# Who multiplies by C and who builds the bands of B: moving work between GpSimd and VectorE in a selective scan

**Trace summary.** How to read it: one execution, slowest core, us unless ns; L and a number is a source line. 1 busy time by engine, 2 the same in 40 slices (tenths; PEclk the granted TensorE clock), 3 DMA queues, 4 the chain that set the end, 5 groups by cost and what they waited for, 6 DMA issues and landing times.

```text
span 597.7 us, 14139 instructions
## 1 busy us (share of the span) xinstructions
PE 496.3 (83%) x4712; PEld 362.8 (61%) x4713; DVE 446.4 (75%) x1060; ACT 328.3 (55%) x804; POOL 367.5 (61%) x332
## 2 busy tenths in 40 slices
PE   2779988969999989889789999607779999999980
PEld 1633444646666656656456766405457799999980
DVE  7736647989999999999998253665857776666664
ACT  2556687945797868778523444216745534444430
POOL 3415873768888979888895577531176524555450
PEclk9999998779999989999999999958879899999995
DMA  7899404050340404223332546689111212222106
GB/s 205 162 253 305 130 1 146 2 212 3 143 141 4 158 6 153 72 88 144 117 104 75 177 146 185 187 279 387 45 56 46 61 43 64 58 56 55 51 18 211
DMA packets 58596, 70.96 MB, mean 119 GB/s; under 512 B 9391, under 2 KB 45830, under 8 KB 55600
## 3 DMA queue, kind: packets, MB, share of 16 engines
q1 hardware_dynamic: 53152, 58.49, 31.0%
q0 software_dynamic: 5392, 11.76, 7.5%
HBM read 50.03 MB, written 21.25 MB: 119 GB/s over the span
## 4 chain that ended last, share of the span: by engine, by line
PE 45%; DVE 34%; issue 8%; ACT 5%; POOL 3%; DMA 3%; SPq 1%; DVEq 0%; POOLq 0%; ACTq 0%
DVE arena L547 17%; PE banks L1548 8%; PE banks L1535 7%; PE banks L1324 5%; PE banks L1197 4%; DVE arena L505 4%; PE banks L1261 4%; PE banks L1111 2%; PE banks L1121 2%; DVE bn L349 2%; PE banks L1390 2%; PE banks L1289 1%; POOL arena L1977 1%; DVE hbuf L728 1%; PE banks L1265 1%
## 5 line engine op out<-in xcount | busy, mean ns | idle before, releaser
L547 DVE TENSOR_TENSOR_SCAN arena<-banks,arena 128x256 f32<-128x256 f32 x256 | 155.1, 665 | 2.0 <-PE banks L1111 2.0
L1977 POOL TENSOR_TENSOR arena<-arena,bd 128x512 f32<-128x512 f32 x94 | 125.8, 1346 | 38.0 <-DVE arena L547 36.4
L1658 ACT ACTIVATE arena<-delta,nega 128x256 f32<-128x256 f32 x256 | 109.9, 497 | 45.2 <-PE banks L1121 37.4
L2068 POOL DMA_INDIRECT pair_rows<-w1b,xnT x48 | 49.6, 1033 | 58.6 <-DVE w1b L810 51.6
L1548 PE MATMUL banks<-arena,hbuf 128*128 x384 | 54.8, 286 | 0.7 <-issue 0.3
L1535 PE MATMUL banks<-xsT,xm 128*128 128x128 f32 x384 | 51.1, 276 | 0.8 <-DVE acc L784 0.8
L1111 PE MATMUL banks<-xnT,xnw 44*128 44x172 f32 x384 | 39.9, 343 | 13.9 <-DVE arena L547 12.9
L1548 PEld LDWEIGHTS banks<-arena,hbuf 128*128 128x128 f32 x384 | 46.5, 191 | 3.5 <-issue 2.0
L1535 PEld LDWEIGHTS banks<-xsT,xm 128*128 128x128 f32 x384 | 46.6, 192 | 1.3 <-DVE acc L784 1.0
L1111 PE MATMUL banks<-hbuf,xnw 44*128 44x172 f32 x384 | 37.7, 329 | 10.3 <-DVE arena L547 10.3
L1111 PEld LDWEIGHTS banks<-xnT,xnw 44*128 44x128 f32 x384 | 31.2, 201 | 22.9 <-issue 13.4
(11 more groups left out here) (298 smaller groups left out, 1044.0 us busy)
## 6 DMA issues: line engine op xcount, KB each, us to landing
bd<-c_rows SPq DMA_DIRECT2D x16, 1024.0 KB, 5.8
expert_rows<-blank SPq DMA_DIRECT2D x8, 1024.0 KB, 9.8
xnT<-expert_rows SPq DMA_DIRECT2D x4, 1024.0 KB, 5.3
bd<-in_w SPq DMA_DIRECT2D x4, 1024.0 KB, 12.7
arena<-in_w SPq DMA_DIRECT2D x4, 1024.0 KB, 13.6
slots_in<-blank POOLq DMA_DIRECT2D x1, 3120.0 KB
xnT<-slots_in SPq DMA_DIRECT2D x48, 65.0 KB, 1.8
xnw<-expert_rows SPq DMA_DIRECT2D x3, 1024.0 KB, 6.4
```

Source lines behind the costliest of these rows:

```text
L547: m = V.tensor_tensor_scan(ring[:, s, r, :], dw_view(s)[:, 2 * (s % 2) + r, :], ring[:, s, r, :], 0.0, ALU.add, ALU.mult)
L1658: m = nc.scalar.activation(ring[:, s, r, :], delta[:, half(s), bass.ds(b * L, L)], ACT.Exp, scale=negs[:, half(s), n:n + 1])
L1977: nc.gpsimd.tensor_tensor(ring[:, s, :, :], ring[:, s, :, :], c_view(par, s), ALU.mult).then_inc(S["z_pool"], 1)
L2068: nc.gpsimd.indirect_dma_start(out=yd, out_offset=bass.IndirectOffsetOnAxis(ap=xs[:, u, P:P + 1].bitcast(I32), axis=0), in_=ys[:, u % 4, : ...
```

**Old kernel.**

| | us |
|---|---|
| median of 3 runs (lowest, highest) | 602.16 (600.04, 602.37) |
| the profiled execution's own time | 599.52 |
| its span (first to last instruction) | 597.7 |
| DVE's first scan, last product of the scan stage (start) | 101.3, 316.8 |
| DVE busy in the span | 446.4 (75%) |
| POOL busy in the span | 367.5 (61%) |
| PE busy in the span | 496.3 (83%) |

**Task.**

```python
Bm = pp[..., D:D + N]
Cm = pp[..., D + N:]
A_bar = jnp.exp(dA)                                  # dA = delta * A
B_bar = (A_bar - 1.0) / dA * (delta[..., None] * Bm[:, :, None, :])
U = X_main[..., None] * B_bar
H = Ab_t * H + U_t                                   # for each token t
y_t = jnp.einsum('bn,bdn->bd', C_t, H)
```

**Modification.** Products: in batches 0 to 6 POOL makes all sixteen, and in batch 7 DVE has steps 5, 10 and 15. Bands: from batch 1 on DVE builds all four quarters of the next batch's bands behind steps 12 to 15, reading B from PSUM (bank 7, where `pro2` now writes it); ACT's copy to `btok` and POOL's bands stay for batch 0 alone. Order: `pro3` now waits for the four quarters, since it overwrites bank 7, and moves on PE from ahead of fill 0 of the next batch to behind y_pair(2,1). The waits on `z_dve` in SP's queue go, and `down` waits for `pro_xe`, no longer for `pro_bte`.

```diff
--- before.py
+++ after.py
@@ -31,8 +31,8 @@
 STARTS = (0, 43, 85)
 GW = WN * WIN * 4
 XW = STARTS[2] + P + 64
-BY_DVE = (3, 7, 11, 15)
-BY_DVE_LAST = (2, 4, 7, 10, 12, 15)
+BY_DVE = ()
+BY_DVE_LAST = (5, 10, 15)
 AHEAD = 5
 HEADS, HD = 8, 16
 SC = 384
@@ -499,7 +499,7 @@
                         add_log(c)
 
             def mult(b, par, s, last=False):
-                if s == min(own_steps(last)) or s == min(k for k in own_steps(last) if k > 7):
+                if s in (5, 10):
                     dve.wait_ge(S[f"c_in{par}{s // 8}"], c_count(b, par))
                 dve.wait_ge(S["scanned"], b * 16 + s + 1)
                 V.tensor_tensor(ring[:, s, :, :], ring[:, s, :, :], c_view(par, s), ALU.mult).then_inc(S["z_dve"], 1)
@@ -523,6 +523,15 @@
                     dve.wait_ge(S["bias_in"], 1)
                 t = acc[:, bass.ds(b * 2, 2), :].rearrange("p t d -> p (t d)")
                 V.tensor_tensor(t, t, o[:, 0:L], ALU.add).then_inc(S["dn_evac"], 1)
+
+            def band(b, par, g):
+
+                dve.wait_ge(S["pro_bt"], b + 1)
+                o = bands[par][:, g * GW:(g + 1) * GW].rearrange("p (q c n) -> p q c n", q=WN, n=4)
+                rows_b = bank[7][:, 0:WN * N].rearrange("p (q n) -> p q n", q=WN)
+                V.tensor_tensor(o, step_pat[:, None, :, None].broadcast_to([P, WN, WIN, 4]),
+                                rows_b[:, :, None, 4 * g:4 * g + 4].broadcast_to([P, WN, WIN, 4]), ALU.mult
+                                ).then_inc(S["bd_ready"], 1)
 
             iota_ps = bank[3][:, 0:P]
 
@@ -547,8 +556,8 @@
                         m = V.tensor_tensor_scan(ring[:, s, r, :], dw_view(s)[:, 2 * (s % 2) + r, :], ring[:, s, r, :],
                                                  0.0, ALU.add, ALU.mult)
                     m.then_inc(S["scanned"], 1)
-                    if s == 0 and b > 0:
-                        mult(b - 1, 1 - par, 15)
+                    if not last and s > 11:
+                        band(b + 1, 1 - par, s - 12)
                     if s - 1 in own_steps(last):
                         mult(b, par, s - 1, last)
                     if b == 0 and s < 12:
@@ -898,7 +907,6 @@
                 for k in range(2):
                     if b > 1:
                         sp.wait_ge(S["z_pool"], by_pool(b - 2, 8 * k + 7))
-                        sp.wait_ge(S["z_dve"], by_dve(b - 2, 8 * k + 7))
                     sp.dma_start(cbc[par][:, 2048 * k:2048 * (k + 1)], crows[par, 2048 * k:2048 * (k + 1)].partition_broadcast(P)
                                  ).then_inc(S[f"c_in{par}{k}"], 16)
 
@@ -913,7 +921,6 @@
             for b in range(2, NB):
                 c_spread(b)
             sp.wait_ge(S["z_pool"], by_pool(6, 15))
-            sp.wait_ge(S["z_dve"], by_dve(6, 15))
             sp.wait_ge(S["ab_ready"], 7 * 16)
             sp.dma_start(b2r, b2_0.rearrange("e d -> (e d)").partition_broadcast(P).rearrange("p (e d) -> p e d", e=E0)
                          ).then_inc(S["b2_in"], 16)
@@ -1077,13 +1084,15 @@
                 for q in range(WN):
                     for j in range(2):
                         at = STARTS[q] + P * j
-                        m = pe.matmul(M0[64 * j:64 * j + 64, q * N:(q + 1) * N], bcur[:, at:at + 64], ident[0:N, 0:N],
+                        m = pe.matmul((M1 if b else M0)[64 * j:64 * j + 64, q * N:(q + 1) * N], bcur[:, at:at + 64], ident[0:N, 0:N],
                                       start=True, stop=True, skip_group_check=True)
                 m.then_inc(S["pro_bt"], 1)
 
             def pro3(b):
 
                 pe.wait_ge(S["cb_ready"], b + 1)
+                if b > 0:
+                    pe.wait_ge(S["bd_ready"], b * 4 + 4)
                 for h in range(NH2):
                     m = pe.matmul(M1[:, h * L:(h + 1) * L], invat[:, h * P:(h + 1) * P], cb[:, :], start=True, stop=True)
                 m.then_inc(S["m_ready"], 1)
@@ -1092,7 +1101,7 @@
 
                 pe.wait_ge(S["yg_ready"], b + 1)
                 if not last:
-                    pe.wait_ge(S["pro_bte"], min(b + 3, NB))
+                    pe.wait_ge(S["pro_xe"], min(b + 3, NB))
                 for c in range(2):
                     for j in range(2):
                         m = pe.matmul(o[:, c * P:(c + 1) * P], yg[:, j, c * P:(c + 1) * P], wdn[:, j, :], start=(j == 0), stop=(j == 1))
@@ -1224,7 +1233,6 @@
                 fill(b, par, 7)
                 y_pair(b, 1, 1, last)
                 if more:
-                    pro3(b + 1)
                     fill(b + 1, 1 - par, 0)
                 else:
                     turn_rows(0)
@@ -1236,7 +1244,9 @@
                 else:
                     up0(0, (0,))
                 y_pair(b, 2, 1, last)
-                if last:
+                if more:
+                    pro3(b + 1)
+                else:
                     up0(0, (1,))
 
             COUNT_AT = (1, 4, 7, 10, 13, 16, 19, 23, 26, 29, 32, 35, 39, 42, 45, 48)
@@ -1637,8 +1647,6 @@
 
             def pro_b(b):
                 act.wait_ge(S["pro_bt"], b + 1)
-                if later(b, 1):
-                    act.wait_ge(S["bd_ready"], b * 4)
                 nc.scalar.activation(btok[:, :, :].rearrange("p q n -> p (q n)"), bank[6][:, 0:WN * N], ACT.Copy
                                      ).then_inc(S["pro_bte"], 1)
 
@@ -1674,8 +1682,6 @@
                             rows_now(b + 1)
                         if s == 13:
                             pro_a(b + 1, 1 - par)
-                        if s == 15:
-                            pro_b(b + 1)
                     if not later(b, 1):
                         if s == 0:
                             size_parts(NC - 1)
@@ -1975,13 +1981,10 @@
                             pool.wait_ge(S[f"c_in{par}{s // 8}"], c_count(b, par))
                         pool.wait_ge(S["scanned"], b * 16 + s + 1)
                         nc.gpsimd.tensor_tensor(ring[:, s, :, :], ring[:, s, :, :], c_view(par, s), ALU.mult).then_inc(S["z_pool"], 1)
-                    if s in (1, 5):
-                        band(b, par, 2 + s // 4)
-                    if more:
-                        if s == 8:
-                            pro_c(b + 1)
-                        if s in (11, 14):
-                            band(b + 1, 1 - par, (s - 11) // 3)
+                    if b == 0 and s in (1, 5):
+                        band(0, 0, 2 + s // 4)
+                    if more and s == 8:
+                        pro_c(b + 1)
                     if b >= NB - 5 and s in at:
                         k = (b - (NB - 5)) * 3 + at[s]
                         gather(k // 4, k % 4)
```

**Forecast.** DVE was taken to set the pace from batch 1 to batch 6. The terms along the path to POOL's last product came to -13.9, less 1.9 given back: -12, from 599.5 to 587.5 profiled, 590 median, range 584 to 598.

**After the run.** The kernel now needs 1.5% less time.

The changed kernel takes 592.23 us (median of 4 runs, 591.87 to 594.0) where the kernel before took 601.57 beside it (600.04 to 602.37): a ratio of 0.9852 with a 95% interval of 0.9807 to 0.9896, 1.5% faster. The profiled execution took 592.16 (span 590.4) against 599.52 (span 597.7): 7.4 less, where the forecast was 12. In the changed file POOL's products are L1983, its gathers L1970, `pro_c` L1954; DVE's bands L532, its scans L556; PE's `fill` L1120, `y_pair` L1130, `pro3` L1097, `pro1a` L1057, `down` L1107.

A forecast was written before the change was run, and what follows sets the result against it.

The forecast's parts named there:

- Bands at 0.6 net, DVE at 22.9 a batch: Batches 4 to 6: four bands at 0.6 us each on top of 20.5 without products, so DVE takes 22.9.
- POOL at 23.9, gathers at 0.98: Batches 4 to 6: POOL's 16 products, `pro_c` and three gathers, which fall from 1.26 to 0.98 us, sum to 23.9.
- PE at 23.6, so POOL is the bound: Batches 4 to 6: PE keeps its 23.6 us of matmuls, so POOL at 23.9 becomes the bound, narrowly.
- Batch 2, "-0.6": Batch 2 takes PE's 23.6 us where it took 24.2: -0.6.
- 0.3 a batch given back for coupling: About 0.3 us in each of six batches, 1.9 together, for engines waiting on one another at two-deep PSUM buffers.
- Batch 7: POOL's first start to last end: 25.3 us for 26.6, -1.3, with three meetings with DVE's products at about 0.3.
- batches 0 and 1, "-1.2" and "-1.7": Batch 0 loses DVE's products 3 and 7, -1.2; batch 1 takes PE's 22.5 us for 24.2, -1.7.
- The rival "no change": PE's clock falls more often or elsewhere; 10 us at the lower level costs some 5, two the gain: 600, chance 0.06.
- Half the gain: Gathers stay at 1.26 or handing over costs 1 to 1.5 us; batches 1 to 6 take about 25: 596, chance 0.23.
- The blocked bands: DVE's bands wait for POOL as the products did; at 1.7 us each a batch takes 27.3: 609, chance 0.04.
- POOL as the bound: POOL bounds all through, gaining 31 products (38 us) and losing 28 bands (29 us), +9: 611, chance 0.02.
- The move of `pro3` at nothing: `pro3` behind y_pair(2,1) costs nothing while POOL or PE sets the pace; POOL may lag some five steps, not eight.

The follow-up runs named there:

- the fillers: Changed kernel with 16 matmuls of unused result ahead of fill 7 of batch 0, where PE waits 4.8 us: 587.48 us, ratio 0.9772 to the kernel before.
- `pro3` earlier: Changed kernel with `pro3` directly behind fill 1 of the next batch, ahead of y_pair(2,1): 592.87 us, ratio 0.9854 to the kernel before.
- the other two edits: Changed kernel with 16 unused matmuls in batch 0 and DVE's old six steps in batch 7; with `pro3` ahead of y_pair(2,1) besides: 587.73 us.
- six products: Changed kernel with DVE keeping its old six steps (2, 4, 7, 10, 12, 15) in batch 7: 588.26 us, ratio 0.9783 to the kernel before.

**Why the prediction was right, and where it missed.**

Direction and range were right. The size was -12 forecast, -7.4 in the profile and -9.3 between medians.

- **DVE is the bound; products blocked by POOL are why**: shown. Putting one more operand in SBUF made the same band more than twice as dear. The Trainium skill (SBUF — State Buffer, Who interferes with whom) names two SBUF inputs as the condition. The runs agree. They don't agree with the length that the prediction took from the page, one GpSimd instruction at most: 2.72 and 3.70 us above, and 3.73 for a band, are two or three of them back to back.
- **Bands at 0.6 net, DVE at 22.9 a batch**: right, 0.665 in the records, about 0.59 net; DVE busy 23.0 of 23.2.
- **POOL at 23.9, gathers at 0.98**: right, 23.90, and 0.98 to 0.99 in batch 4.
- **PE at 23.6, so POOL is the bound**: wrong in two ways. The term was 0.4 too high. PE takes 23.2 when it never waits; I had read it off a stretch in which PE waits, where its busy time comes out at 23.57 for the same matmuls. And POOL, though slower at 23.9, does not set these batches: it falls behind within its slots, PE goes on at 23.2, and the lag is paid in batch 7, as the sum had it for batch 3 alone. On the total this made little difference. From correction 3 to the last sums the forecast was -10.4, measured -10.9.
- **Batch 2, "-0.6"**: -1.6 measured, the same 0.5 to 0.6 of PE and a kernel before at 24.6, not 24.2.
- **0.3 a batch given back for coupling**: not there in batches 2 to 6.
- **Batch 7**: POOL was to take 25.3 from its first product to its last. It starts that product at 281.28 + 2 x 1.24 = 283.76 (the third of a run of four) and ends at 308.76: 25.0. Two of the three meetings with DVE's products cost far more than 0.3, but they cost DVE, and through `finish` PE.
- **The step that failed: batches 0 and 1, "-1.2" and "-1.7".** The sum took PE's 22.5 us without a wait for batch 1 and DVE's two products for batch 0, and left PE's long wait of 4.6 and its half clock as they had been. They were covered by DVE but for 1.74 us. Uncovered, with two more short waits behind the long one, they are the larger part of the +1.9 and +2.2: the fillers take back 4.9 us of the 7.0 by which these two batches missed the forecast. The other 2.1 stay with the clock at 1.00. The sum left DVE's own operations with two SBUF inputs in batch 0 at their old price, and they were blocked like the products: L465 took 2.33 us in every kernel in which POOL makes all products of batch 0 and 1.26 in the three in which it makes twelve. And batch 1 took 23.1 at full clock, not 22.5. The rival "no change" had the mechanism of the larger part and its price, some 5 us for one episode. I gave it 0.06 as a case of its own with two episodes, and put no episode into the forecast, although one stood in the rows. With it the sum would have been -12 + 5 = -7. That this is close to -7.4 is partly luck: the blocked operations and the 1.4 us behind the scan are missing in it, and the 1.9 for coupling and the gain of batch 2 make up for them.
- **The rivals.** Half the gain was to come from batches of 25; they took (282.47 - 140.19) / 6 = 23.7, so its figure was near and its reason wrong. The blocked bands and POOL as the bound are both real, each in the kernel that has only its half or its operand place.
- **The move of `pro3` at nothing**: its own run shows no difference in the total. DVE's wait of 2.00 for it in batch 0 is gone with the 16 fillers, though `pro3` stands where it stood. Where they kept the clock, the earlier `pro3` changed batches 0 and 1 from 56.05 to 55.60 us.

Open: what starts the half clock in batch 4 of both kernels with `pro3` earlier, alone and with the other two edits, without a long wait ahead of it. It cost 3.2 us in each (26.38 for 23.17), and none of the six profiles with `pro3` at its new place and B in PSUM has it, so it seems to belong to the earlier `pro3`. Nothing was tried for that. The 1.4 us behind the scan are likely no part of the change: from the end of PE's last sums to the end of the span it is 279.5 in the changed kernel, 281.6 with `pro3` earlier and 277.7 with six products, in stages that are the same in all three. That the half clock makes most of the loss in batches 0 and 1 rests on the fillers (4.7 us back, between chips) and on the profile with `pro3` earlier. How much of it reaches DVE through `pro3` and how much through the fills isn't separated; its waits in the rows are 2.00 for `pro3` and 2.49 for a fill.

**What to carry to other kernels.**

Where two engines block each other, count the load that a move takes off both, and look whether it has to be paired with a move the other way: each half of this change alone was 1% slower, the pair 1.5% faster. One operand in PSUM rather than SBUF was worth 4.4% here, with the same operations on both engines. When the bound moves from one engine to another within 1 us, list what the old bound had covered, half-clock stretches of TensorE first, and put their cost into the sum. When GpSimd gets more work, look also for VectorE's other instructions with two SBUF inputs beside it.

**What the runs showed of the hardware that was not expected.**

- A VectorE product with both inputs in SBUF waits through several GpSimd instructions in a row, an indirect DMA among them: 3.70 us at 305.61, with a gather from 305.25 and products to 308.76 beside it, where the shortest such product took 0.66. Two instructions of L465 took 2.33 us beside a GpSimd product and 1.26 without one.
- GpSimd suffers little from it: a gather 1.26 for 0.98.
- TensorE fell to half clock behind waits of 2.57 to 4.80 us, mostly for 8 us and more (8.6 behind 3.22, 10 behind 2.57). With unused matmuls in one wait of 4.8 us it stayed at 1.00 from 118 to 277, waits of 0.75 and 1.27 included. In two kernels it fell to half for some 7 us in batch 4 with no wait ahead of it.
- A band with an input in PSUM, broadcast and read in runs of four elements, took 0.665 us for 516 elements, as long as the plain 512-element operation of L510 (0.660).
